# A mixture-of-experts block in a vision kernel: every token through all eight experts, or through its two

**Profiler page.** One profiled execution on the slowest core, in us unless ns is written; L12 is line 12 of the kernel. 1 busy time (PEld: TensorE's weight loads), 2 busy tenths in 40 slices (PEclk: granted clock), 3 DMA queues, 4 the chain that ended last, 5 costly groups with the idle time before them and its releaser, 6 DMA issues.

```text
span 235.0 us, 4118 instructions
## 1 busy us (share of the span) xinstructions
PE 189.0 (80%) x1402; PEld 162.8 (69%) x1402; DVE 172.2 (73%) x389; ACT 109.9 (47%) x246; POOL 108.1 (46%) x103
## 2 busy tenths in 40 slices
PE   1799999576798899699999886798794999687811
PEld 1588886464567647579999686698694899686800
DVE  1044555999968754972659979969979789899684
ACT  0042463440565443733478374475491494645420
POOL 0021350557664402604827559158186258380862
PEclk9999999999797979967999999799998699999985
DMA  6996036436000008803112304204204000000012
GB/s 193 369 361 208 0 115 189 151 83 189 9 3 0 3 0 308 319 1 90 48 46 48 133 1 97 82 0 100 78 0 100 3 4 0 3 3 0 6 44 48
DMA packets 12664, 20.18 MB, mean 86 GB/s; under 512 B 1552, under 2 KB 8680, under 8 KB 12392
## 3 DMA queue, kind: packets, MB, share of 16 engines
q1 hardware_dynamic: 11208, 18.43, 24.7%
q10 hardware_dynamic: 1440, 1.55, 2.3%
HBM read 17.15 MB, written 2.70 MB: 84 GB/s over the span
## 4 chain that ended last, share of the span: by engine, by line
DVE 39%; PE 31%; issue 11%; DMA 6%; ACT 5%; POOL 4%; DVEq 1%; SPq 1%; ACTq 0%; POOLq 0%
DVE w_p L1074 9%; PE psum L1459 6%; PE psum L1437 6%; DVE hid_lh L1014 6%; PE psum L1174 5%; DVE hid_lh L1017 4%; DMA early<-in_tok_w 3%; DVE early L1059 3%; DVE arena L806 2%; PE psum L1386 2%; ACT hid_lh L706 2%; DMA arena<-shift_scratch 2%; DVE mx L815 2%; DVE rs L824 2%; DVE arena L817 1%
## 5 line engine op out<-in xcount | busy, mean ns | idle before, releaser
L1459 PE MATMUL psum<-w_h,hid_lh 128*128 128x256 f32 x256 | 54.8, 297 | 14.8 <-DVE early L1059 10.0
L1459 PEld LDWEIGHTS psum<-w_h,hid_lh 128*128 128x128 f32 x256 | 43.9, 199 | 17.9 <-DVE early L1059 11.5
L1459 PE MATMUL psum<-w_l,hid_lh 128*128 128x256 f32 x128 | 37.4, 292 | 0.0
L706 ACT ACTIVATE hid<-psum,b_cols 128x528 f32<-128x528 f32 x32 | 22.3, 696 | 19.3 <-PE psum L1437 18.6
L1014 DVE TENSOR_TENSOR hid_lh<-hid,hid_lh 128x8 fp32r<-128x8 f32 x32 | 18.3, 571 | 16.3 <-ACT hid_lh L706 16.2
L1074 DVE SCALAR_TENSOR_TENSOR w_p<-early,neg_mean,g_rows 128x256 f32<-128x256 f32 x29 | 27.7, 955 | 2.2 <-POOL e_scale L504 1.5
L1437 PE MATMUL psum<-xT_h,w_h 128*128 128x264 f32 x128 | 27.6, 292 | 0.2 <-ACT hid_lh L706 0.2
L1437 PE MATMUL psum<-xT_h,w_l 128*128 128x264 f32 x128 | 27.2, 289 | 0.0
L1437 PE MATMUL psum<-xT_l,w_h 128*128 128x264 f32 x128 | 27.0, 288 | 0.0
L385 POOL TENSOR_TENSOR w_l<-w_raw,w_h 128x1024 fp32r<-128x1024 f32 x8 | 19.7, 2463 | 13.3 <-ACT w_h L402 13.3
L1078 DVE SCALAR_TENSOR_TENSOR acc<-w_p,e_scale,acc 128x256 f32<-128x256 f32 x29 | 24.9, 859 | 1.0
(11 more groups left out here) (206 smaller groups left out, 370.2 us busy)
## 6 DMA issues: line engine op xcount, KB each, us to landing
w_raw<-in_w SPq DMA_DIRECT2D x16, 512.0 KB, 3.9
shift_scratch<-arena SPq DMA_DIRECT2D x4, 528.0 KB, 3.3
arena<-shift_scratch SPq DMA_DIRECT2D x8, 260.0 KB, 3.8
early<-in_patches SPq DMA_DIRECT2D x4, 384.0 KB, 9.1
b_rows<-in_b SPq DMA_DIRECT2D x1, 1024.0 KB, 4.8
g_rows<-in_ln_g SPq DMA_DIRECT2D x1, 1024.0 KB, 6.9
early<-in_tok_w SPq DMA_DIRECT2D x2, 384.0 KB, 5.8
C<-in_consts ACTq DMA_DIRECT2D x1, 475.5 KB, 6.2
```

The source lines that it names most:

```text
L706: nc.scalar.activation(dst.rearrange("p (a n) -> p a n", a=2), psum[:, 2 * (m % 2):2 * (m % 2) + 2, 0:HALF], ACT.Gelu, bias=b1_cols[:, bas ...
L1459: last = mm(psum[:, 4 + t % 2, 0:D], hid_lh[:, p, m, c0:c0 + P], w[:, p, cols], start=(m == 0 and not low and w is w2_h), stop=(m == FC - ...
```

**Old kernel.**

- Median of 3 runs: 237.29 us (235.33 to 237.37)
- The profiled execution: 236.86 us, its span 235.0 us
- TensorE matmuls, busy: 189.0 us (80%), 1402 records
- VectorE, busy: 172.2 us (73%), 389 instructions
- ScalarE, busy: 109.9 us (47%)
- GpSimd, busy: 108.1 us (46%), 103 instructions
- Mean granted clock of TensorE: 0.926 of full speed
- Chain that ended last, by engine: VectorE 39%, TensorE 31%, issue 11%, DMA 6%

**Computes.**

```python
scores = xt @ gate_w
ew, ei = jax.lax.top_k(scores, K)          # K = 2
ew = jax.nn.softmax(ew, axis=-1)
mask = ei[None, :, :] == jnp.arange(E)[:, None, None]
wE = jnp.sum(ew[None, :, :] * mask, axis=-1)
h = jax.nn.gelu(jnp.einsum('td,edf->etf', xt, w1) + b1[:, None, :], approximate=False)
o = jnp.einsum('etf,efd->etd', h, w2) + b2[:, None, :]
y = _layernorm(xt[None, :, :] + o, ln_g[:, None, :], ln_b[:, None, :])
out = jnp.einsum('et,etd->td', wE, y)
```

**Patch.** Each token goes only to its two experts. Per token and choice, the expert, and the rank in that expert's list (from matmuls with a triangular and an all-ones matrix) are worked out; a second matmul with one-hot rows turns them into lists of rows and of destinations. Sixteen tiles of 128 rows are always computed: one for each expert, and eight for what an expert's list has beyond 128 rows, whose expert number is read from SBUF into a register (`value_load`). A tile's rows are gathered from `x_rows` in HBM by an indirect DMA of GpSimd, turned, put through both layers as plain float32, normed, and scattered to `y_rows` in HBM. At the end both rows of each token are loaded, weighted and added. The diff, cut to its core:

```diff
+TILES = 2 * E
+TOK = B * S
+SLOTS = 2 * TOK
...
+            sp.wait_ge(sems["ac_ps"], T)
+            load_w2(0)
+            for dst, src, s in ((b2_rows, b2, s_b2), (g_rows, ln_g, s_g), (lnb_rows, ln_b, s_lnb)):
+                sp.dma_start(dst[:, :, :], src.rearrange("(o e) d -> o e d", o=1).broadcast_to([P, E, D]))\
+                    .then_inc(s, 16)
+            for e in range(1, 4):
+                load_w2(e)
+            sp.wait_ge(sems["pv_ps"], T)
+            for e in range(4, E):
+                load_w2(e)
+            sp.wait_ge(sems["experts"], 1)
+            for j in range(E):
+                e = sp.value_load(expert_of[0:1, j:j + 1], min_val=0, max_val=E - 1)
+                if j >= 3:
+                    sp.wait_ge(sems["hid_ps"], E + j - 2)
+                sp.dma_start(w1_more[:, j % 3, :].rearrange("p (k n) -> p k n", k=DC),
+                             w1[bass.ds(e, 1)].rearrange("o (k p) n -> p (o k) n", p=P)).then_inc(s_more[j % 3], 16)
...
-        def split_w1(eng, e, p, landed):
-            eng.wait_ge(s_w1raw[p], landed)
-            eng.wait_ge(sems["w1h"], e + 1)
-            nc.gpsimd.tensor_tensor(w1_l[:, p, :], w1_raw[:, p, :], w1_h[:, p, :].bitcast(F32), ALU.subtract)\
-                .then_inc(sems["w1l"], 1)
...
-        def w1_high(act, e, p, landed):
-            act.wait_ge(s_w1raw[p], landed)
-            if not isinstance(e, int) or e >= 2:
-                act.wait_ge(sems["hid_ps"], FC * (e - 1))
-                act.wait_ge(sems["w1l"], e - 1)
-            nc.scalar.activation(w1_h[:, p, :], w1_raw[:, p, :], ACT.Copy).then_inc(sems["w1h"], 1)
...
+        def expert(eng, j):
+            return j if j < E else eng.value_load(expert_of[0:1, j - E:j - E + 1], min_val=0, max_val=E - 1)
...
+            def gather(j):
+                if j == 0:
+                    pool.wait_ge(sems["x_out"], 16 * (T + 1))
+                    pool.wait_ge(sems["gidx"], 1)
+                    pool.wait_ge(sems["te_ps"], 2 * T)
+                    pool.wait_ge(sems["te0_ps"], T)
+                elif j == E:
+                    pool.wait_ge(sems["gidx"], 2)
+                if j >= 4:
+                    pool.wait_ge(sems["r"], j - 3)
+                nc.gpsimd.indirect_dma_start(xg[:, j % 4, :], None, x_rows,
+                                             bass.IndirectOffsetOnAxis(ap=gidx[:, j:j + 1], axis=0),
+                                             bounds_check=TOK - 1, oob_is_err=False).then_inc(s_xg[j % 4], 16)
+            def scatter(j):
+                if j == 0:
+                    pool.wait_ge(sems["sidx"], 1)
+                elif j == E:
+                    pool.wait_ge(sems["sidx"], 2)
+                pool.wait_ge(sems["y"], j + 1)
+                nc.gpsimd.indirect_dma_start(y_rows, bass.IndirectOffsetOnAxis(ap=sidx[:, j:j + 1], axis=0),
+                                             y[:, j % 3, :], None,
+                                             bounds_check=SLOTS - 1, oob_is_err=False).then_inc(s_y[j % 3], 16)
+            for j in range(4):
...
+                pool.wait_ge(sems["evar"], j + 1)
+                nc.gpsimd.tensor_tensor(e_rstd[:, j % 2:j % 2 + 1], e_var[:, j % 2:j % 2 + 1],
+                                        C[:, at["power"][0]:at["power"][0] + 1], ALU.pow).then_inc(sems["erstd"], 1)
+                if j + 4 < TILES:
+                    gather(j + 4)
+                scatter(j)
...
+            def x_turned(n):
+                rows = P if n < T else B
+                act.wait_ge(sems["xt"], n + 1)
+                act.dma_start(x_rows[n * P:n * P + rows, :], xn[:, n, :] if n < T else xn_cls[:, :])\
+                    .then_inc(sems["x_out"], 16)
...
+            def gathered_turned(j):
+                act.wait_ge(sems["gx_ps"], j + 1)
+                if j >= 2:
+                    act.wait_ge(sems["hid_ps"], j - 1)
+                nc.scalar.activation(xgT[:, j % 2, :, :],
+                                     psum[:, 4 + j % 2, 0:DC * P].rearrange("p (k n) -> p k n", k=DC), ACT.Copy)\
+                    .then_inc(sems["gx_ev"], 1)
+            def hidden(j):
+                if j == E:
+                    act.wait_ge(sems["experts"], 1)
+                e = expert(act, j)
+                if j >= 2:
+                    act.wait_ge(sems["o_ps"], j - 1)
+                act.wait_ge(sems["hid_ps"], j + 1)
+                for m in range(FC):
+                    nc.scalar.activation(hidT[:, j % 2, m, :], psum[:, 6 + j % 2, m * P:(m + 1) * P], ACT.Gelu,
                                          bias=b1_cols[:, bass.ds(e, 1), m]).then_inc(sems["gelu"], 1)
...
+            def choose(n0, m):
+                dve.wait_ge(sems["gate_ps"], n0 + m)
+                for n in range(n0, n0 + m):
+                    nc.vector.max(top[:, n, :], gate_ps(n)).then_inc(sems["tops"], 1)
+                dve.wait_ge(sems["tops"], 2 * n0 + m)
+                for n in range(n0, n0 + m):
+                    nc.vector.max_index(top_at[:, n, :], top[:, n, :], gate_ps(n)).then_inc(sems["tops"], 1)
+                dve.wait_ge(sems["tops"], 2 * n0 + 2 * m)
+                ns, ks = slice(n0, n0 + m), slice(2 * n0, 2 * (n0 + m))
+                link(nc.vector.tensor_copy(top_atf[:, ns, :], top_at[:, ns, 0:2]))
+                link(nc.vector.tensor_tensor(pick[:, ks, :], const("iota").unsqueeze(1).to_broadcast([P, 2 * m, E]),
+                                             top_atf[:, ns, :].rearrange("p n k -> p (n k)").unsqueeze(2)
+                                             .to_broadcast([P, 2 * m, E]), ALU.is_equal))
+                pair = pick[:, ks, :].rearrange("p (n k) e -> p n k e", k=2)
+                nc.vector.tensor_tensor(chosen[:, ns, :], pair[:, :, 0, :], pair[:, :, 1, :], ALU.add)\
+                    .then_inc(sems["chosen"], m)
+                dve.wait_ge(sems["chosen"], n0 + m)
...
+            def place(n0, m):
+                ks = slice(2 * n0, 2 * (n0 + m))
+                dve.wait_ge(sems["ranked"], n0 + m)
+                link(nc.vector.tensor_tensor(picked[:, ks, :].rearrange("p (n k) e -> p n k e", k=2),
+                                             pick[:, ks, :].rearrange("p (n k) e -> p n k e", k=2),
+                                             rank_ps(n0, m).rearrange("p (n e) -> p n e", n=m).unsqueeze(2)
+                                             .to_broadcast([P, m, 2, E]), ALU.mult))
+                link(nc.vector.tensor_reduce(rank[:, ks], picked[:, ks, :], AX, ALU.add))
+                for i in range(2 * n0, 2 * (n0 + m)):
+                    nc.vector.tensor_scalar(lane[:, i, :], dconst("lane"), rank[:, i:i + 1], None, ALU.is_equal)\
+                        .then_inc(sems["placed"], 1)
...
+            def indices(i):
+                dve.wait_ge(sems["place_ps"], i + 1)
+                cols = slice(i * E, (i + 1) * E)
+                nc.vector.tensor_copy(gidx[:, cols], place_ps[i][:, 0:E]).then_inc(sems["gidx"], 1)
...
+            link(nc.vector.tensor_tensor(full_of[:, :, :], count_ps.unsqueeze(2).to_broadcast([P, E, 4]),
+                                         dconst("full").unsqueeze(1).to_broadcast([P, E, 4]), ALU.is_gt))
+            link(nc.vector.tensor_reduce(extra[:, :], full_of[:, :, :], AX, ALU.add))
...
+            nc.vector.tensor_scalar(expert_of[:, :], expert_f[:, :], float(E - 1), None, ALU.min)\
+                .then_inc(sems["experts"], 1)
...
+            for i in range(NK):
+                nc.vector.tensor_scalar(lane[:, i, :], dconst("lane"), lane_n[:, i:i + 1], None, ALU.is_equal)\
+                    .then_inc(sems["placed"], 1)
...
+            def plus_b2(j):
+                if j == 0:
+                    dve.wait_ge(s_b2, 16)
+                elif j == E:
+                    dve.wait_ge(sems["experts"], 1)
+                dve.wait_ge(s_xg[j % 4], 16 * (j // 4 + 1))
+                dve.wait_ge(sems["gx_ps"], j + 1)
+                e = expert(dve, j)
+                nc.vector.tensor_tensor(xg[:, j % 4, :], xg[:, j % 4, :],
+                                        b2_rows[:, bass.ds(e, 1), :].rearrange("p o d -> p (o d)"), ALU.add)\
+                    .then_inc(sems["xb"], 1)
+                return e
+            def normed(j, e):
+                p = j % 2
+                dve.wait_ge(sems["o_ps"], j + 1)
+                dve.wait_ge(sems["xb"], j + 1)
+                nc.vector.tensor_tensor(res[:, p, :], psum[:, 1 + p, 0:D], xg[:, j % 4, :], ALU.add)\
                     .then_inc(sems["r"], 1)
+                dve.wait_ge(sems["r"], j + 1)
+                link(nc.vector.bn_stats(e_stats[:, p, :], res[:, p, :]))
+                link(nc.vector.bn_aggr(e_mv[:, p, :], e_stats[:, p, :]))
+                nc.vector.tensor_scalar(e_var[:, p:p + 1], e_mv[:, p, 1:2], EPS_FFN, None, ALU.add)\
+                    .then_inc(sems["evar"], 1)
+                if j == 0:
+                    dve.wait_ge(s_g, 16)
+                    dve.wait_ge(s_lnb, 16)
```

(196 more changed lines are left out.)

668 lines of the change are left out of this document (173 added, 495 removed).

**Estimate beforehand.** It took TensorE to set the pace of the 16 tiles if the clock holds; 91 us before the experts + 23 lists + 63 tiles + 8 register reads + 10 tail + 4 clock = 199, stated as 203 us, range 187 to 236 us.

**After the run.** Faster: a run takes 8.2% less time than it did.

The changed kernel takes 215.51 us (median of 4 runs, 213.69 to 218.08) against 236.31 us in the same series, a ratio of 0.9182 with a 95% interval of 0.8986 to 0.9378: 8% faster, inside the range, 12.5 us above the point. The profiled execution took 213.69 us with a span of 211.5 us; the span before was 235.0 us.

The account below looks back on a forecast made before the run.

Parts of the forecast that it names:

- three quarters of the rows dropped: In the expert work: the change drops three quarters of the rows, along with the splits of weights and hidden values.
- What a pass costs TensorE: Per new tile: eight float32 products of 128 columns, four of 256, 1.8 + 1.9 us, with two transposes about 3.9 us.
- TensorE sets the pace if the clock holds: In the tile loop: TensorE, not VectorE (about 2.8 us a tile), bounds the 16 tiles, 63 us.
- 63 us for the passes: In the tile loop: 16 tiles at TensorE's pace, if the clock holds, take 63 us.
- 8 us for reading expert numbers into registers: Eight tiles read their expert number on each engine, perhaps 1 us each, which no profile row prices.
- 4 us for the clock: At the first tiles: the idle stretch before them may lower the clock, some 4 us.
- From the last normalised rows to the first pass: Before the first tile is normed: some 80 small VectorE operations for lists, TensorE round trips and first gather, 23 us.
- The tail: After the tiles: last scatter, load of both rows, ten weighted adds and the store, about 10 us, all exposed.
- The rival: On GpSimd: 32 indirect transfers at 3.5 us make a tile 7.5 us, the end 244 us; chance of slower 0.13.

**Why the prediction held, and which of its terms were off.**

**Main cause.** The kernel got faster because it makes 16 passes of 128 rows through the experts instead of 32. That stretch fell from 115.7 us (32 passes, 3.73 us apart) to 71.8 us (16 passes, 4.79 us apart). It is not that the new passes are cheaper: with 32 of them, and the lists given as constants, the kernel took 288.23 us against 237.68 us before; with eight of the 16 left out it took 171.22 us, 5.2 us of span for each. Of the 43.9 us won, 15.0 us are lost ahead of the first pass and 5.4 us behind the last. And the passes are slower than they need be: TensorE waits 18.8 us for gathered rows, 13.2 us of it between passes. With eight row buffers instead of four these 13.2 us were gone and the kernel took 196.72 us. The prediction spoke of three quarters of the rows dropped; of rows that are computed, full tiles and all, the change drops half.

**What a pass costs TensorE** was put at 3.9 us: right. With the waits gone it measured 3.74 us, in 0.22 us of transposes, 1.79 us for the hidden layer and 1.73 us for the output layer. That it equals the 3.73 us between passes before is chance. In the window from 124 to 175 us the kernel before had TensorE busy 43.1 us and VectorE 45.2 us, neither of them full; with eight row buffers they were busy 51.0 and 34.3 us. Per pass of 3.73 us that is TensorE 3.2 then and 3.7 us now, VectorE 3.3 then and 2.5 us now: plain float32 without splits took work from VectorE and gave TensorE more.

**"TensorE sets the pace if the clock holds"** was the step that failed. The prediction reckoned engine by engine, in busy time, and left out a loop that no engine's busy time shows: residual, statistics, power (0.73 us), then issue to landing of a gather (median 3.9 us, of which GpSimd is busy 1.06 us). Where it was followed through it took 6.9 us, and TensorE had one pass of 3.7 us to do meanwhile. The loop put the passes 4.79 us apart. The sum came near by luck: 63 us for the passes, 8 us for reading expert numbers into registers and 4 us for the clock make 75 us where the 16 passes took 71.8 us. The 8 us were wrong: with the experts as constants the kernel took 216.62 us, no less than the 215.51 us with loads, and with eight row buffers and all loads kept TensorE was busy 51.00 of 51 us in the loop. The 4 us between the sum of 199 and the forecast of 203 us had no term behind them.

**From the last normalised rows to the first pass** was put at 23 us and took 33.0 us (90.2 to 123.2 us), the largest miss, 10 us. The lists were priced as small VectorE operations at 0.2 us. Those fit: nearly all took 0.15 to 0.25 us in the trace. What was sized too small is the rest of this stretch, put down as round trips to TensorE and the first gather: TensorE's part ran at a clock of 0.50 (91 to 108 us). This is the timeline of the changed kernel:

```profile
106.96 0.69 PE L1377 MATMUL psum<-C,arena 128*128 128x128 f32 x2 [4.24 <-DMA arena<-x_rows,gidx]
...
109.52 3.62 PE L1398 MATMUL psum<-arena,w_all 128*128 128x128 f32 x16
...
112.93 4.40 PE L1363 MATMUL psum<-tab,early 128*128 128x16 f32 x20
...
117.74 3.62 PE L1398 MATMUL psum<-arena,w_all 128*128 128x128 f32 x16
...
121.15 2.00 PE L1417 MATMUL psum<-arena 128*128 128x256 f32 x8
```

From the arrival of the first gathered rows at 106.96 us to the end of the first output at 123.15 us it is 16.2 us. Two hidden layers and the second set of list products stand in line ahead of that output, all of them at half clock. With 45 extra products put in to lift the clock, the same two layers took 1.95 us each and the list products 2.40 us, some 5 us less, but the extra products delayed the first gather by 3.5 us and the kernel took 212.18 us. With the lists as constants the first pass came 15.3 us earlier and the kernel took 197.33 us.

**The tail** was put at 10 us and took 16.5 us from the last residual to the end. The chain of waits of the changed kernel:

```profile
199.08 2.16 DMA y_rows<-arena,sidx
201.25 3.22 DMA early<-y_rows
204.57 0.49 DVE h_tok L1059
205.09 0.89 DVE h_tok L1059 x2
...
208.74 0.47 DVE h_cls L1059
```

The parts named were right, scatter, load, weighted adds and store. From the last scatter on they took 12.4 us (199.08 to 211.5). The norm, the power and the wait for the issue ahead of the scatter, 4.1 us (194.97 to 199.08 us), were not counted.

**The rival**, that 32 indirect transfers at 3.5 us each fill GpSimd and push the end to 244 us, did not come about: issuing a gather took GpSimd 1.08 us and a scatter 1.02 us (medians). Its kernel of truth was the latency, not the load: each gather stands behind the power of a tile, and landed 3.9 us after its issue.

**What to carry to other kernels.**

When work is sent only where it is needed, count passes before and after and the distance between them; the passes left out are the gain, and making the lists, the first gather and the last scatter were paid in full here, since nothing covered them. For a ring of buffers filled by indirect transfers, add up the whole loop from the use of a buffer through issue and landing to the next use, not the busy time of each engine, and give it enough buffers to cover that loop: four to eight took 18.8 us off here. Judge the cost of a pass apart from the number of passes, by a run with as many passes as before; to judge the number format by itself, keep everything else, which no run here did. And take the distance of passes from the middle of the loop: the last ones have less to do beside them and come closer.

**What the runs showed of the hardware.**

- An indirect transfer of 128 rows of 1 KB takes GpSimd 1.0 to 1.3 us, and the rows of a gather land 2.8 to 6.2 us after the issue (median 3.9 us), those of a scatter 2.1 to 4.6 us (median 2.5 us).
- TensorE can count as busy for 4.00 of 4 us and stay at its lower clock of 1.2 GHz. In the kernel with extra products in the stretch of the lists, the granted clock was 0.50 in each window of 4 us from 92 to 104 us, with most of the products 8 or 16 columns wide and some extra ones of 128. In the long run of products of 128 columns that began at 106.17 us it rose: 0.72 from 108 to 112 us, 1.00 from 112 us on. The Trainium skill, page "TensorE: Matmul & The Clock Gate", section "Part 1: The HAM clock gate (the "warmup" mystery)", says that the throttled state is the default and activity lifts it. The rise here agrees.
- In the changed kernel one wait of 2.29 us for gathered rows was followed by a hidden layer at half clock, 3.58 instead of 1.95 us, so this wait cost 2.29 + 1.63 = 3.9 us, 1.7 times its length. Waits of 2.64 and 2.55 us later in the same trace were not: the hidden layers behind them took 1.95 us. So the longest waits of this trace were not the ones behind which the clock was low. The granted clock (the 0.50 and the 1.00) behind the first and the second of these waits:

```profile
160.00:162.00 2.00, 2.00 (x11) 2.00 (x11) 0.00 (x0) 0.00 (x0) 1.01 (x1) 0.50 0.38 102
170.00:172.00 2.00, 1.40 (x13) 1.40 (x14) 0.82 (x2) 0.38 (x1) 1.50 (x3) 1.00 0.01 0
```

- A plain float32 pass of 128 rows, with eight products of 128 columns, four of 256 and two transposes, took TensorE 3.74 us at a granted clock of 1.00.
